# First transfers reordered and eight identity matmuls ahead of TensorE's first work, in an eight-core fused tower kernel

## The edit

`w_v` moves from ScalarE's queue to SyncE's, behind the first columns of x. The first rows of x move ahead of the three tiny parameters. TensorE multiplies the identity by itself eight times into `mix_b`, ahead of its first transposes; nothing reads that result.

```diff
+REHEARSALS = 8
...
             sp.dma_start(rows["k"][:], w_k).then_inc(rows_in["k"], 16)
             load_columns(0)
+            sp.dma_start(rows["v"][:], w_v).then_inc(rows_in["v"], 16)
+            load_rows(0)
             sp.dma_start(tb1[:], tok_b1).then_inc(scorer_in, 16)
             sp.dma_start(tw2[:], tok_w2).then_inc(scorer_in, 16)
             sp.dma_start(tb2[:], tok_b2.broadcast_to([P, 1])).then_inc(scorer_in, 16)
-            load_rows(0)
             sp.dma_start(rows["q"][:], w_q).then_inc(rows_in["q"], 16)
...
+            def rehearse():
+
+                for i in range(REHEARSALS):
+                    mm(mix_b[:, 0:P], ident[:], ident[:], start=True, stop=True, skip_group_check=True)
+
...
             pe.wait_ge(ident_ok, 2)
+            rehearse()
             turn_weights(0)
...
             act.dma_start(tw1[:], tok_w1).then_inc(tok_in, 16)
-            act.dma_start(rows["v"][:], w_v).then_inc(rows_in["v"], 16)
             act.wait_ge(ident_ok, 4)
```

## The program it belongs to

```python
h = jnp.tanh(x @ W1 + b1);  energy = h @ W2 + b2          # scorer, x is (16, 1, 1024, 256)
weights = softmax(energy over an axis of length 1)
h = (x * weights).sum(axis=1)                             # (16, 1024, 256)

xn = layernorm(h)
k, v, q = (xn @ W.T as 32 blocks of 8, for W_k, W_v, W_q)
def step(S, (k, v, q)):                                   # 16 steps, S is 8 x 8 for each block
    k = k / (norm(k) + 1e-6)
    S = tanh(S + outer(v - S @ k, k))
    return S, (S @ q) * silu(S @ q)
h = h + scan(step)

xg = layernorm(h).reshape(8, 2048, 256)                   # 8 groups with weights of their own
h = h + ((xg @ W1.T + b1) @ W2.T + b2)
```

## Baseline

| what | value |
|---|---|
| median of 3 runs | 217.21 us (217.19 to 219.18) |
| span of the profiled execution, slowest core (core 5) | 216.5 us |
| spans of the 8 cores | 209.3 to 216.5 us |
| busy on core 5: PE, DVE, POOL, ACT | 85%, 80%, 69%, 55% |
| chain that ended last, by engine | POOL 40%, PE 21%, issue 17%, DVE 8%, ACT 8%, DMA 4% |
| first state (tanh, L619) begins: core 5, core 1, core 3 | 25.31, 23.96, 20.84 us |
| span: core 5, core 1, core 3 | 216.5, 213.2, 209.3 us |
| scorer matmul (L381) begins: core 5, core 1, core 3 | 9.57, 8.20, 7.67 us |
| scorer matmul takes: core 5, core 1, core 3 | 3.75, 3.37, 3.41 us |

### Its profile

The page is one execution under the profiler, slowest core; times in us unless marked ns, Lnnn a source line. Parts: engine busy times, 40 slices in busy tenths (PEclk is TensorE's granted clock), DMA queues, the critical chain, the costliest instruction groups (busy, mean ns, idle before and its releaser), DMA issues.

```text
span 216.5 us, 3191 instructions; the slowest of 8 cores (209.3 to 216.5 us)
## 1 busy us (share of the span) xinstructions
PE 183.5 (85%) x1002; PEld 149.4 (69%) x1002; DVE 172.4 (80%) x247; ACT 118.1 (55%) x284; POOL 148.8 (69%) x156
## 2 busy tenths in 40 slices
PE   0499789797977988688999998699999999969994
PEld 0268577676865967567888786578887877857772
DVE  2264897979879999999989889989899898982301
ACT  2125755468474659745646553546465564655640
POOL 1004299895589998697989898659898989718110
PEclk9999999998799999999999999799999999999999
DMA  6799999400000054003900660029005600000002
GB/s 171 188 259 336 331 319 344 167 3 2 3 0 0 0 210 182 0 0 93 345 5 0 214 223 3 0 73 351 16 2 198 241 29 0 24 22 2 26 25 73
DMA packets 7440, 24.23 MB, mean 112 GB/s; under 512 B 1280, under 2 KB 3456, under 8 KB 5376
## 3 DMA queue, kind: packets, MB, share of 16 engines
q1 hardware_dynamic: 7136, 23.64, 32.6%
q10 hardware_dynamic: 288, 0.39, 0.7%
HBM read 21.93 MB, written 2.10 MB: 111 GB/s over the span
## 4 chain that ended last, share of the span: by engine, by line
POOL 40%; PE 21%; issue 17%; DVE 8%; ACT 8%; DMA 4%; POOLq 0%; SPq 0%; ACTq 0%; DVEq 0%
POOL ret_prod L304 19%; POOL out_half L315 11%; PE fold_b L494 5%; DMA xt<-x_cols 4%; POOL key L294 3%; PE fold_b L381 3%; DVE upd L793 3%; PE mix_b L478 3%; POOL rstd L321 3%; PE mix_b L394 2%; POOL out_half L317 2%; PE rec_b L358 2%; ACT L597 2%; DVE out_prod L810 2%; PE fold_b L388 2%
## 5 line engine op out<-in xcount | busy, mean ns | idle before, releaser
L494 PE MATMUL fold_b<-w1g,w2g 128*128 128x257 f32 x256 | 66.4, 389 | 5.2 <-ACT wc L675 5.2
L304 POOL TENSOR_TENSOR ret_prod<-state,key 128x1024 f32<-128x1024 f32 x30 | 59.0, 1968 | 4.4 <-ACT state L619 4.3
L494 PEld LDWEIGHTS fold_b<-w1g,w2g 128*128 128x128 f32 x256 | 45.8, 195 | 12.6 <-issue 8.3
L793 DVE SCALAR_TENSOR_TENSOR upd<-del,gain_sq,key 128x1024 f32<-128x1024 f32 x32 | 41.0, 1280 | 4.4 <-PE del L358 4.0
L619 ACT ACTIVATE state<-total 128x1024 f32<-128x1024 f32 x30 | 31.7, 1055 | 17.7 <-DVE total L803 17.7
L315 POOL TENSOR_TENSOR out_half<-out_prod 128x512 f32<-128x512 f32 x32 | 40.8, 1276 | 0.0
L810 DVE SCALAR_TENSOR_TENSOR out_prod<-state,gain,qry_b 128x1024 f32<-128x1024 f32 x32 | 40.6, 1268 | 0.3
L803 DVE TENSOR_TENSOR total<-state,upd 128x1024 f32<-128x1024 f32 x30 | 36.6, 1220 | 1.0
L358 PE MATMUL rec_b<-ident,ret_prod 128*128 128x128 f32 x240 | 32.2, 277 | 3.1 <-POOL ret_prod L304 2.4
L358 PEld LDWEIGHTS rec_b<-ident,ret_prod 128*128 128x128 f32 x240 | 27.5, 143 | 9.4 <-POOL ret_prod L304 7.6
L321 POOL TENSOR_TENSOR rstd<-ve,mhalf 128x1 f32<-128x1 f32 x16 | 8.8, 549 | 25.8 <-ACT ve L642 25.8
(11 more groups left out here) (86 smaller groups left out, 254.9 us busy)
## 6 DMA issues: line engine op xcount, KB each, us to landing
w1g<-ffn_w SPq DMA_DIRECT2D x8, 1028.0 KB, 6.4
w2g<-ffn_w SPq DMA_DIRECT2D x8, 1024.0 KB, 8.8
xt<-x_cols SPq DMA_DIRECT2D x4, 512.0 KB, 12.4
x<-x_rows SPq DMA_DIRECT2D x4, 512.0 KB, 11.0
out<-h SPq DMA_DIRECT2D x16, 128.0 KB, 4.0
wk_rows<-w_k SPq DMA_DIRECT2D x1, 256.0 KB, 3.2
wv_rows<-w_v ACTq DMA_DIRECT2D x1, 256.0 KB, 4.3
wq_rows<-w_q SPq DMA_DIRECT2D x1, 256.0 KB, 9.5
```

What stands on the lines that cost most here:

```text
L304: tt(ret_prod[:, h].rearrange("p (c i) -> p c i", i=BLK), state[:, h].rearrange("p (c i) -> p c i", i=BLK), key[:, n, h * HKEY:(h + 1) * H ...
L494: last = mm(fold_b[:, 0:DIM + 1], w2g[:, g % RING, o, h * P:(h + 1) * P], w1g[:, g % RING, o, :], start=(o == 0), stop=(o == OT - 1), skip ...
L793: stt(upd[:].rearrange("p (j c) -> p j c", j=BLK).rearrange("p j (n i) -> p j n i", i=BLK), del_b[h][:, 0:P].rearrange("p (n i) -> p n i", ...
```

## Measured

New time over old: 1.0066, so slower.

The changed kernel took 218.85 us (median of 20 runs, 217.73 to 220.56) where the kernel before took 217.84 us in the same comparison (20 runs, 216.88 to 219.39). The ratio is 1.0066, 95% interval 1.0043 to 1.0089: slower by two thirds of a per cent. In some executions the cores of one die show a lower granted clock and the time is some per cent longer; ratios and mean spans leave those out.

What follows compares the result with a forecast made beforehand. The prediction took the start to be bound by tanh waiting for the tiny parameters, with TensorE working in written order. Tanh and energies summed to +0.3 - 0.8 = about -0.5 us, giving 216.8 us, range 214.4 to 218.8.

Steps and rivals of the forecast that it cites:

- What bounds the start: First 20 us: tanh needs scorer matmul and tiny parameters; parameters land at 13 to 14 us, so a faster score can't help.
- a late start reaches the end almost whole: Everything hangs on the first keys, so an earlier first state reaches the end of the span almost whole.
- The energies at the higher level, 0.8 us given back: Energies after tanh on core 5, 1.87 us before, would run at TensorE's higher level, giving back 0.8 us.
- way to the other side: Parameters land at 15 us, 1.6 us later than tanh began before, and the clock falls in the gap: 218.5 us.
- the sum: Start of the kernel, core 5: +0.3 - 0.8 = about -0.5 us, with a clock that may or may not hold.
- tanh +0.3 us: Tanh on core 5, begun at 13.36 us before, would move by 0 to +0.6 us, waiting for the tiny parameters.
- keys 0: First keys could give 1.5 us more at the higher level, but slow keys were expected everywhere, so nothing was counted.

## Looking back

### Why the prediction was wrong

**What bounds the start: right in kind, off in time.** The prediction said that tanh needs three tiny parameters beside the score, that they would now queue behind the first rows of x and land at 13 to 14 us, and that a faster score could therefore not be used. On seven of eight cores tanh was released by a parameter (one before), and it began at 12.76 us in the mean instead of 12.00, while the score, where it ran at full rate, ended 2.6 to 4.2 us ahead of tanh. The last parameter landed at 12.5 us in the mean (11.5 to 13.4 us), where it had landed at 10.3 us; 1.6 of these 2.2 us come from its later issue (4.6 instead of 3.0 us), the rest from a longer way (7.9 instead of 7.3 us). The Trainium skill, page "DMA: Bandwidth & Descriptors", section "Queues, rings and completion order", says that each DMA engine takes the descriptors of a ring in order. The trace agrees as far as it goes: in all 64 profiled core executions the three parameters landed in the order of their issue. It does not hold for every pair: on core 3 of the changed kernel the first parameter landed at 11.1 us and the rows of x, issued ahead of it, at 12.9 us.

**That a late start reaches the end almost whole: right.** In all 64 core executions of the eight profiles (the kernel before, the changed kernel twice and five variants) the span is the begin of the first state plus 188.4 to 191.4 us, while the first state itself begins anywhere from 19.03 to 27.25 us. From before to changed the mean first state moved by 2.38 us and the mean span by 1.86 us.

**The energies at the higher level, 0.8 us given back: wrong.** On core 5 they took 1.87 us again. Before, TensorE had not yet come up to its higher level there: the score just ahead of them took 3.75 us. In the changed kernel the score took 1.88 us, so the clock had been up, and it fell before the energies began: the granted clock is 1.00 until 11 us, 0.64 from 11 to 13 us and 0.50 (1.2 GHz) from 13 to 17 us, while TensorE stood idle for 3.99 us ahead of the energies. One loss took the place of the other. The Trainium skill, page "TensorE: Matmul & The Clock Gate", section "HAM oscillation — how this bites in real kernels", describes this: a burst, a wait for a transfer, and the next burst at half rate. The trace agrees, with those figures. The prediction had this fall of the clock in its way to the other side, at 218.5 us, but tied to parameters that land at 15 us; 12.5 us was enough.

**On core 5 the sum came out by luck.** It was tanh +0.3 us, energies -0.8 us, keys 0, together -0.5 us. Measured on core 5: tanh -0.69 us (12.67 instead of 13.36 us, since it had waited there for the score and the score now ended sooner), energies 0.00, keys +0.15 us, and the first state -0.53 us. Two wrong terms cancelled.

**The step that failed: the sum was made on one core.** The prediction said that keys at half rate were to be expected on every core, and counted that as nothing, since core 5, the slowest of the one profiled execution, had keys of 3.41 us already. But six of the eight cores had keys of 1.97 us, and a price that the worst core has paid is new for the others. In the profiles the means moved by 0.76 us (tanh), 0.50 us (energies) and 1.12 us (keys), which is 2.38 us together, and the mean first state moved by 2.38 us, from 22.44 to 24.82 us. That is one execution against one: in a second profile of the changed kernel the mean first state is 23.41 us. Over ten executions of it the mean core is 1.22 us longer than before and the slowest 1.30 us. Which core is the slowest changes from one execution to the next (seven of the eight had their turn in the 19 executions behind the changed kernel's ratio), so the time is a maximum over eight draws, and when six of eight draws worsen the maximum rises. That the maximum rises in this way is argued from these figures. On core 5 alone the profiled span fell from 216.5 to 215.9 us, about the -0.5 us that had been forecast, while the time rose by 1.01 us.

**The number.** The forecast of 216.8 us was on the wrong side, and its range ended at 218.8 us, 0.05 us under the measured median. Part of the distance of 2.05 us is not of the change: the forecast started from 217.21 us, the median of three runs, and over 20 runs the kernel before takes 217.84 us, 0.63 us more.

**The main cause.** The first 512 KB of the rows of x are issued ahead of three tiny parameters in one queue, as are 256 KB of `w_v`; tanh waits for the last parameter, TensorE waits for tanh, and its clock falls to 1.2 GHz, so that energies and first keys cost up to twice. With only the parameters put back ahead of the rows, rehearsals and `w_v` as changed, the ratio to the kernel before is 0.9955 (0.9908 to 1.0003) in place of 1.0066 (1.0043 to 1.0089), and the mean first state begins at 22.23 us in place of 24.82 (23.41 in the second profile). With the order left as changed and the wait filled with 14 more identity matmuls the ratio is 0.9994 (0.9953 to 1.0035), and seven of eight cores have keys of 1.97 us: that is the part of the clock. Over the 56 core executions of the other seven profiles, tanh released by a parameter was followed by keys of over 2.4 us in 25 of 28 cases, tanh released by the score in 5 of 28; in those five the score itself had taken 3.75 us, at half rate to its end.

**What stays open.** Whether the order alone makes the 0.7%, and how it splits. The late parameters are needed for it, as putting them back shows. But the rows of x moved alone give 0.9990 (0.9956 to 1.0023), with the mean core 0.90 us longer, against 1.0074 (1.0032 to 1.0116) and 1.22 us for the whole change in the same comparison; the whole order without rehearsals gives 1.0021 (0.9982 to 1.0061), the rehearsals alone 1.0021 (0.9968 to 1.0073). By these ratios `w_v` and the rehearsals have a share in the time of the slowest core. The heads of the profiles, the stretches up to the first state, do not explain it: they say that the order makes the late cores, with or without rehearsals (24.61 us without, 24.82 and 23.41 us in the two profiles with them). That the rehearsals lengthen the idle stretch by ending the score sooner is not shown: the mean wait ahead of the energies is 1.27 us without them, and 2.73 and 1.36 us in the two profiles with them. Open too is why the last parameter lands some 2 us behind the rows ahead of it. Not tried: to let tanh wait for `tb1` alone, the only parameter that it reads, which landed at 9.9 us in the mean where the last one landed at 12.5 us.

### What to carry to other kernels

Before transfers are reordered, list for each early instruction every input that it waits for, the tiny ones too, and those that it waits for only because they share a semaphore: half a kilobyte issued behind 768 KB more of its queue than before landed 2.2 us later here. Work given to TensorE to raise its clock is of no use if a wait lets the clock fall before the real work begins; with the wait filled, keys took 1.97 us on seven of eight cores. On several cores price a change on each core's own timeline, not on the slowest core of one profile: that core may have paid already what all others will pay now.

### What the runs showed of the hardware that was not expected

- The granted clock of the profile can miss the level at the start. In the kernel before it reads 1.00 on core 5 in every stretch of the first 30 us, while the score took 3.75 us there and 1.88 us in the changed kernel. Once the clock had been up and fell, the record showed it (0.50). At the start the durations of equal matmuls have to be read.
- The same eight rehearsals raised the clock in time for the score on six of eight cores in one execution of the changed kernel (1.88 to 1.96 us) and for most of it on two of eight in another (2.12 and 2.31 us; 3.2 to 3.75 us on the others).
- Equal cores of one launch differ by microseconds at the start: in the kernel before the first columns let the score begin at 7.17 us on core 4 and at 9.78 us on core 2.
- Three transfers of 0.5 KB, issued one behind the other, landed 1.4 and 2.6 us apart: at 8.5, 10.0 and 12.5 us on core 5 of the changed kernel. The last one took 8.6 us from issue to landing in both orders.
